# Four conditional layers on one core: order of score tiles, last layer and first FFN product, and the engine of two masked key copies

## The chip, the cores and the metric

One core of a Trainium2 chip. The metric is the device time of one execution in microseconds. The kernel is written by hand for each engine: every engine has its own list of instructions in a fixed order, and semaphores are the only order between the lists.

## The reference, cut to what matters

The input x has 128 sequences of 32 tokens with 128 channels. Four layers follow each other, each added to its own input, and each with a choice that depends on the sequence:

```python
x = x + L0(x)   # pooling: softmax over tokens of tanh(x W1 + b1) v, with one of three masks per sequence
x = x + L1(x)   # attention, 16 heads of 8 channels: dense with a bias or sparse, by sequence
x = x + L2(x)   # FFN 128 -> 512 -> 128 with relu; low-rank correction of one of 8 experts per sequence
x = x + L3(x)   # FFN 128 -> 512 (gelu) -> 128; 32 of the output channels by one of 16 experts
```

Two details are needed later. The keys have a bias: K = x Wk^T + bk. And a head's scores are the products of its 8 query channels with its 8 key channels:

```python
scores = einsum('bhqd,bhkd->bhqk', Q, K) * scale
```

## The kernel before, in words

The 4096 tokens are worked on in 8 blocks of 512 (NBLK = 8, TOK = 512; 16 sequences in a block, four quarters g = 0 to 3 of 128 tokens). Channels lie on the partitions, tokens on the free axis. Weight and data of the larger products are split into a high and a low part, so that each such product is three matmuls (`parts3`, L658 to L664: high times high, low weight times high data, high weight times low data).

The lists of the engines are software-pipelined. One step `step_of(n, last)` holds, for the block n, the attention (scores, softmax, weighting of the values, output projection); for the block n-1 the FFN of layer 2 (`low`, `hidden`, `hidden_expert`, `out2`, `out2_turned`) and the first product of layer 3 (`fc1`); for the block last = n-2 the last product of layer 3 (`final`, four quarters) and its store; and for the block n+1 layer 0 (`scorer_in`, `scorer_out`, `pooling`) and the query and key projections (`queries`, `keys`). Step 1 has no `last` and step 7 no next block; they are written out, steps 2 to 6 are one loop. What stands before step 1 is block 0 and the preparation of weights (TensorE's `expert_wo` products among it); what stands after step 7 is the tail.

Masked keys. The four heads of a group share 32 partitions, and the product of the scores is made for the four at once on tiles of 32x32. So that each head sees only its own 8 channels, there are four copies of the keys, kb[:, h, :] for h = 0 to 3, each the projected keys plus bias, times a column of zeros and ones (C_HEAD). In the kernel before VectorE makes all four, out of the PSUM region pA0, with one instruction each (`keys`, L1051 to L1055). In the loop, copy 0 comes after x2 (`x2`, L1089) and before the low half of x2 (`x2_low`, L1093), and copies 1 to 3 come after it. The first instruction of the next step on VectorE is `mask_low` (L1105 to L1109), then the evacuation of the first score quarter (`score_max`, L1061, and its maximum, L1064).

ScalarE, in the second half of a step: the Gelu table, `ffn_out`, `queries` (L448: the query projection plus bias out of pA1), `gelu` 0, `x2_high` (L478: the high half of x2), `gelu` 1 to 3 (L469); then the next step with the Exp table, the scorer's tanh, `values` (L454), `token_major` (L487) and the exponentials (L461).

Scores. There is one place in PSUM for one quarter of scores (`score_cols`), so `scores(n, g)` waits until VectorE has evacuated quarter g-1 (sc_sb). VectorE adds the bias, GpSimd subtracts the row maximum (L342), ScalarE takes the exponential, VectorE transposes (`turn`, L1070), and TensorE weighs the values with it (`weigh`, L650); `weigh(n, 2)` needs the first two quarters normalised (on_sb), as they share PSUM.

The first FFN product has four chunks c, each of six matmuls: `hidden` (three) and `hidden_expert` (three). Chunk 3 uses the PSUM bank of chunk 0 again and waits for ScalarE's relu of it.

TensorE's list in a step is thus: `low`, `scorer_in`, `values`, `final` 0, `scores` 0, `token_major`, `scorer_out`, `final` 1, `scores` 1, `final` 2, `scores` 2, `final` 3, `scores` 3, `weigh` 0, chunk 0, `weigh` 1, chunks 1 and 2, `weigh` 2, chunk 3, `weigh` 3, then `out2` 0 to 3 with `pooling` between the last two, `attn_out`, `out2_turned`, `queries`, `keys`, `fc1` 0 to 3. VectorE's `result` (L1123) adds all four quarters of `final`, and stands between `turn` 1 and `score_max` 3.

GpSimd, besides the subtraction: the copies of the expert rows for `final` (`expert_weights`, L368), `biased_x3` (L357) and `biased_x1` (L350). SyncE issues all transfers; in a step the store of a block, the loads of x, and 16 per-row weights for `out2` (L273), each once the group that it overwrites has been used.

## Time and profile before

| what | value |
|---|---|
| runs | 283.79, 284.65, 295.37 us (median 284.65) |
| the profiled execution | 281.79 us, span 280.0 us |
| granted TensorE clock, mean | 0.994 of full speed |
| TensorE busy | 247.5 us (88%) |
| VectorE busy | 201.9 us (72%) |
| ScalarE busy | 132.3 us (47%) |
| GpSimd busy | 105.5 us (38%) |
| DMA | 48.80 MB, 174 GB/s in the mean |

The span goes from the first to the last instruction of the profiled execution. Busy times are sums of recorded instructions; TensorE's products overlap in part, so a busy TensorE is not one at its peak, and the distance from start to start of neighbouring products tells more than their lengths. In the rows below an arrow in brackets gives the idle time ahead of an instruction and what ended it.

### The profile page before, as it was taken

The page shows a single profiled execution, that of the slowest core. Times are in us where ns is not written, and L with a number is a line of the kernel's source. Part 1 is how long each engine was busy: PE and PEld are TensorE (multiplying, and loading weights), DVE is VectorE, ACT ScalarE, POOL GpSimd, SP SyncE. Part 2 cuts the span into 40 slices and gives each one's busy share as a digit, 9 for nine tenths or more (in the row PEclk, how much of TensorE's full clock was granted, in tenths as well). Part 3 has the DMA queues.
Part 4 walks back from the last instruction along what each step waited for, and adds up shares of the span by engine and source line. Part 5 has one row for each costly group of instructions (what it writes and reads, how often), then busy time and mean ns, then how long its engine had stood idle before and what let it go on. Part 6 is the DMA issues. An engine that isn't in the chain of part 4 may idle for free.

```text
span 280.0 us, 13447 instructions
## 1 busy us (share of the span) xinstructions
PE 247.5 (88%) x5226; PEld 177.3 (63%) x5226; DVE 201.9 (72%) x397; ACT 132.3 (47%) x221; POOL 105.5 (38%) x203
## 2 busy tenths in 40 slices
PE   0088999867999899999999999999999999999965
PEld 0053644445867677768776877687768776668945
DVE  2983898799588866987698769886988699451031
ACT  3041174345358352935293529352945293526131
POOL 6060682317321632164216421642164216410350
PEclk9999799999999999999999999999999999999999
DMA  5969834477577715774576347744774676077511
GB/s 166 349 149 230 178 111 118 126 229 224 182 225 239 198 65 148 226 196 145 150 221 216 125 148 214 226 124 142 218 213 140 204 241 196 2 211 239 158 40 40
DMA packets 35953, 48.80 MB, mean 174 GB/s; under 512 B 11201, under 2 KB 16065, under 8 KB 35794
## 3 DMA queue, kind: packets, MB, share of 16 engines
q1 hardware_dynamic: 35922, 48.38, 59.4%
q8 instruction: 21, 0.34, 0.5%
q14 instruction: 10, 0.08, 0.1%
HBM read 44.17 MB, written 4.19 MB: 173 GB/s over the span
## 4 chain that ended last, share of the span: by engine, by line
PE 73%; DVE 10%; issue 5%; DMA 4%; POOLq 3%; POOL 1%; SPq 1%; ACT 1%; DVEq 0%
PE pB L709 9%; PE pB L660 7%; PE pB L664 6%; PE pB L661 6%; PE pB L742 5%; PE pV L650 4%; DMA ffn_s<-ffn_w_dram 4%; PE pX L635 4%; PE pB L777 3%; PE pV L656 3%; PE pX L660 3%; PE pX L664 3%; DVE sc L1061 3%; PE pX L661 3%; PE pB L778 3%
## 5 line engine op out<-in xcount | busy, mean ns | idle before, releaser
L368 POOL COPY rw<-e3t_s 128x128 f32 x128 | 38.7, 303 | 52.0 <-issue 42.6
L342 POOL TENSOR_TENSOR sc<-sc,rmax 128x512 f32<-128x512 f32 x32 | 33.6, 1051 | 58.1 <-DVE rmax L1064 57.9
L461 ACT ACTIVATE ex<-sc 128x512 f32<-128x512 f32 x32 | 20.1, 628 | 27.5 <-POOL sc L342 27.5
L742 PE MATMUL pB<-rw,hT 128*32 128x128 f32 x960 | 32.7, 275 | 0.3 <-issue 0.3
L709 PE MATMUL pB<-rw,hT 128*32 128x128 f32 x896 | 28.1, 274 | 0.7 <-issue 0.7
L742 PEld LDWEIGHTS pB<-rw,hT 128*32 128x32 f32 x960 | 25.0, 109 | 4.4 <-issue 3.7
L660 PE MATMUL pB<-x_h,ffn_h 128*128 128x512 f32 x50 | 22.8, 456 | 3.4 <-DVE x_h L1115 2.4
L709 PEld LDWEIGHTS pB<-rw,hT 128*32 128x32 f32 x896 | 24.0, 110 | 2.2 <-issue 1.9
L1061 DVE SCALAR_TENSOR_TENSOR sc<-pX,bias 128x512 f32<-128x512 f32 x32 | 21.7, 678 | 4.9 <-PE pX L635 4.6
L1054 DVE TENSOR_SCALAR kb<-pX,bqk,cols_s 128x512 f32<-128x512 f32 x32 | 24.2, 800 | 0.7 <-PE pX L664 0.7
L1070 DVE STREAM_TRANSPOSE pt<-ex 128x512 f32<-128x512 f32 x32 | 22.3, 696 | 1.6 <-ACT ex L461 1.6
L465 ACT ACTIVATE hT<-pB 128x512 f32<-128x512 f32 x28 | 16.6, 594 | 14.1 <-PE pB L664 13.5
L1064 DVE TENSOR_REDUCE rmax<-sc 128x16 f32<-128x512 f32 x32 | 21.9, 686 | 1.1
L635 PE MATMUL pX<-kb,qs 32*32 32x128 f32 x1024 | 16.7, 279 | 5.6 <-DVE sc L1061 4.1
L664 PE MATMUL pB<-x_l,ffn_h 128*128 128x512 f32 x50 | 20.8, 415 | 0.1
L454 ACT ACTIVATE vb<-pV 32x512 f32<-32x512 f32 x32 | 20.1, 629 | 1.3 <-PE pV L622 0.7
L661 PE MATMUL pB<-x_h,ffn_l 128*128 128x512 f32 x50 | 19.7, 394 | 0.0
L1045 DVE TENSOR_TENSOR x1T<-pX,xT 128x512 f32<-128x512 f32 x8 | 5.5, 687 | 19.7 <-PE pX L602 19.7
L650 PEld LDWEIGHTS pV<-vb,pt 128*32 128x32 f32 x1024 | 11.6, 111 | 12.6 <-issue 11.0
L357 POOL TENSOR_TENSOR x3b<-x3T,fbias 128x512 f32<-128x512 f32 x8 | 8.4, 1051 | 29.2 <-DVE x_l L1117 29.2
L635 PEld LDWEIGHTS pX<-kb,qs 32*32 32x32 f32 x1024 | 8.3, 102 | 15.0 <-issue 14.8
L469 ACT ACTIVATE hT<-pB,cols_s 128x512 f32<-128x512 f32 x15 | 10.3, 687 | 14.7 <-PE pB L664 14.7
(185 smaller groups left out, 504.0 us busy)
## 6 DMA issues: line engine op xcount, KB each, us to landing
rw<-w_d SPq DMA_DIRECT2D x128, 256.0 KB, 3.0
rw<-fc2t_dram SPq DMA_DIRECT2D x4, 768.0 KB, 13.8
xT<-xt_dram SPq DMA_DIRECT2D x8, 256.0 KB, 2.9
xN<-xn_dram SPq DMA_DIRECT2D x8, 256.0 KB, 2.6
w_d<-rw SPq DMA_DIRECT2D x4, 512.0 KB, 3.2
out_dram<-o_s SPq DMA_DIRECT2D x7, 256.0 KB, 2.6
e3t_s<-e3t_dram SPq DMA_DIRECT2D x1, 1024.0 KB, 11.5
ffn_s<-ffn_w_dram SPq DMA_DIRECT2D x1, 896.0 KB, 11.0
```

The source lines that it names most:

```text
L342: pool.tensor_tensor(sc[:, g % 2, :, :], sc[:, g % 2, :, :], rmax[:, g % 2, :].unsqueeze(2).to_broadcast([P, H, S]), ALU.subtract).then_in ...
L368: pool.tensor_copy(rw[:, r, :, SHARED:D], e3t_s[:, bass.ds(e, 1), :, :].rearrange("p o c n -> p (o c) n"))\
L635: last = mm(score_cols[S * q:S * q + S, H4 * hg:H4 * hg + H4, :], qs[k, tok], kb[k, :, tok], start=True, stop=True)
L650: last = mm(pV[S * h4:S * h4 + S, at_col:at_col + w], pt[:, g % 2, h, :], vb[:, g, h, :, :], start=True, stop=True)
L660: mm(ps, w[0], x[0], start=start, stop=False)
L661: mm(ps, w[1], x[0], start=False, stop=False)
L664: return mm(ps, w[0], x[1], start=False, stop=stop)
L709: last = mm(ps[S * q:S * q + S, P * g:P * g + P], of[:, c, tok], rw2[:, Q4 * g + q, c, :], start=(c == 0), stop=(c == FC - 1))
L742: last = mm(ps[S * q:S * q + S, P * g:P * g + P], hT[:, c, tok], rw[:, Q4 * g + q, c, :], start=(c == 0), stop=(c == FC - 1))
L1054: ts(kb[:, h, :], pA0[:, :], bqk[:, 1:2], cols_s[:, C_HEAD + h:C_HEAD + h + 1], ALU.add, ALU.mult).then_inc(k_sb, 1)
L1061: stt(sc[:, g % 2, :, :], score_cols, SCALE, bias[:, bass.ds(t, 1), :].to_broadcast([P, H, S]), ALU.mult, ALU.add).then_inc(sc_sb, 1)
L1070: dve.transpose(pt[:, g % 2, :, :], ex[:, g % 2, :, :]).then_inc(pt_sb, 1)
```

## The change

Three things are changed.

- Masked keys: copies 0 and 1 are made by ScalarE (`keys`, right behind `queries`): Identity with a scale per partition (the C_HEAD column) and a bias per partition. For this the bias has to be masked as well: a new tile bkm = C_HEAD x bk, made once by GpSimd. VectorE makes copies 2 and 3, after a wait for both of ScalarE's (ka_sb), between `x2` and `x2_low`; nothing of the keys is left after `x2_low`.
- Order of scores and last layer: each `scores(n, g)` stands ahead of `final(last, g)`, and `token_major` and `scorer_out` follow `final` 0.
- First FFN product: in the loop and in step 7 all four chunks stand in one run between `weigh` 1 and `weigh` 2. In step 1 chunk 0 stays behind `scores` 1, and chunks 1 to 3 are one run in the same place.

```diff
@@ gpsimd, preparation
+            pool.tensor_tensor(bkm[:, :], cols_s[:, C_HEAD:C_HEAD + H4], bqk[:, 1:2].to_broadcast([P, H4]),
+                               ALU.mult).then_inc(bqk_sb, 1)
             pool.wait_ge(wqk_sb, 1)
@@ scalar
+            def keys(i):
+                at(act, k_ps, i + 1)
+                for h in range(2):
+                    act.activation(kb[:, h, :], pA0[:, :], ACT.Identity, bias=bkm[:, h:h + 1],
+                                   scale=cols_s[:, C_HEAD + h:C_HEAD + h + 1]).then_inc(ka_sb, 1)
...
-            act.wait_ge(bqk_sb, HG)
+            act.wait_ge(bqk_sb, HG + 1)
...
             expert_wo(0)
+            keys(0)
             queries(0)
...
             queries(1)
+            keys(1)
             x2_high(0)
...
                     queries(n + 1)
+                    keys(n + 1)
                 gelu(n - 1, 0)
@@ tensor
-                at(pe, k_sb, H4 * i)
+                at(pe, k_sb, 2 * i)
+                at(pe, ka_sb, 2 * i)
...
-                    at(pe, k_sb, H4 * (i + 1))
+                    at(pe, ka_sb, 2 * (i + 1))
+                    at(pe, k_sb, 2 * (i + 1))
...
                 values(n)
+                scores(n, 0)
                 if last is not None:
                     final(last, 0)
-                scores(n, 0)
-                if last is not None:
                     token_major(last)
                 if next_block:
                     scorer_out(n + 1)
-                if last is None:
-                    scores(n, 1)
+                scores(n, 1)
+                if last is not None:
+                    final(last, 1)
+                else:
                     hidden(n - 1, 0)
                     hidden_expert(n - 1, 0)
-                if last is not None:
-                    final(last, 1)
-                    scores(n, 1)
+                scores(n, 2)
                 if last is not None:
                     final(last, 2)
-                scores(n, 2)
+                scores(n, 3)
                 if last is not None:
                     final(last, 3)
-                scores(n, 3)
                 weigh(n, 0)
-                if last is not None:
-                    hidden(n - 1, 0)
-                    hidden_expert(n - 1, 0)
                 weigh(n, 1)
-                hidden(n - 1, 1)
-                hidden_expert(n - 1, 1)
-                hidden(n - 1, 2)
-                hidden_expert(n - 1, 2)
+                for c in range(1 if last is None else 0, FC):
+                    hidden(n - 1, c)
+                    hidden_expert(n - 1, c)
                 weigh(n, 2)
-                hidden(n - 1, 3)
-                hidden_expert(n - 1, 3)
                 weigh(n, 3)
@@ vector
-            def keys(i, heads=range(H4)):
-                at(dve, k_ps, i + 1)
+            def keys(i, heads=(2, 3)):
+                at(dve, ka_sb, 2 * (i + 1))
...
                     x2(n)
-                    keys(n + 1, (0,))
+                    keys(n + 1)
                     x2_low(n)
...
-                if next_block:
-                    keys(n + 1, range(1, H4))
```

## Rows read from the trace of the kernel before

**Rows 1.** Table by stretches, one loop turn: length, busy of each engine (instructions), clock, DMA.

```profile
170.59:198.65 28.06, 27.50 (x648) 20.62 (x648) 23.04 (x45) 15.48 (x27) 10.87 (x22) 1.00 0.58 177
```

**Rows 2.** Timeline, TensorE, one loop turn: start, length, line, operation, idle ahead.

```profile
169.37 0.39 PE L660 MATMUL pB<-x_h,ffn_h 128*128 128x512 f32 x1
...
169.83 0.40 PE L664 MATMUL pB<-x_l,ffn_h 128*128 128x512 f32 x1
...
170.52 1.16 PE L622 MATMUL pV<-attn_s,x1T 128*128 128x128 f32 x8
171.61 1.08 PE L742 MATMUL pB<-rw,hT 128*32 128x128 f32 x32
172.62 0.52 PE L635 MATMUL pX<-kb,qs 32*32 32x128 f32 x32
...
173.92 1.10 PE L742 MATMUL pB<-rw,hT 128*32 128x128 f32 x32
...
178.50 0.51 PE L635 MATMUL pX<-kb,qs 32*32 32x128 f32 x32 [0.39 <-DVE sc L1061]
178.94 0.47 PE L650 MATMUL pV<-vb,pt 128*32 128x36 f32 x32
179.34 0.50 PE L660 MATMUL pB<-x_h,ffn_h 128*128 128x512 f32 x1
...
180.92 0.47 PE L650 MATMUL pV<-vb,pt 128*32 128x36 f32 x32
...
186.38 0.47 PE L650 MATMUL pV<-vb,pt 128*32 128x36 f32 x32
186.69 2.83 PE L709 MATMUL pB<-rw,hT 128*32 128x128 f32 x96
```

**Rows 3.** Timeline, ScalarE, the same turn.

```profile
165.73 0.69 ACT L448 ACTIVATE qs<-pX,bqk 128x512 f32<-128x512 f32 x1 [1.57 <-PE pX L664]
167.49 0.69 ACT L469 ACTIVATE hT<-pB,cols_s 128x512 f32<-128x512 f32 x1 [1.08 <-PE pB L664]
168.08 0.62 ACT L478 ACTIVATE x_h<-x2T 128x512 fp32r<-128x512 f32 x1
...
174.72 0.60 ACT L487 ACTIVATE x3n<-pB 128x512 f32<-128x512 f32 x1
176.19 0.63 ACT L461 ACTIVATE ex<-sc 128x512 f32<-128x512 f32 x1 [0.87 <-POOL sc L342]
```

**Rows 4.** Timeline, VectorE, the same turn.

```profile
168.73 0.95 DVE L1093 TENSOR_TENSOR x_l<-x2T,x_h 128x512 fp32r<-128x512 f32 x1 [0.51 <-ACT x_h L478]
169.60 2.23 DVE L1054 TENSOR_SCALAR kb<-pX,bqk,cols_s 128x512 f32<-128x512 f32 x3
...
177.08 0.70 DVE L1070 STREAM_TRANSPOSE pt<-ex 128x512 f32<-128x512 f32 x1
177.71 0.65 DVE L1061 SCALAR_TENSOR_TENSOR sc<-pX,bias 128x512 f32<-128x512 f32 x1
...
179.62 0.65 DVE L1123 TENSOR_TENSOR o_s<-pB,x3n 128x512 f32<-128x512 f32 x1
```

**Rows 5.** Groups by form (busy us, mean ns), then one line's lengths (ns min/median/max).

```profile
L465 ACT ACTIVATE hT<-pB 128x512 f32<-128x512 f32 x28 | 16.6, 594 | 14.1 <-PE pB L664 13.5
...
L448 ACT ACTIVATE qs<-pX,bqk 128x512 f32<-128x512 f32 x8 | 5.5, 688 | 17.1 <-PE pX L664 17.1
...
L1093 DVE TENSOR_TENSOR x_l<-x2T,x_h x7: 683/939/950, 55.3 to 224.9; 128x512 fp32r<-128x512 f32 x7
```

**Rows 6.** Timeline, GpSimd, the same turn.

```profile
168.09 1.04 POOL L350 TENSOR_TENSOR x1b<-x1T,bo_eff 128x512 f32<-128x512 f32 x1
```

**Rows 7.** Timeline, SyncE's queue, the same turn.

```profile
164.56 18.21 SPq L273 DMA_DIRECT2D rw<-w_d  x16
```

**Rows 8.** Timeline, ScalarE and TensorE, step 1.

```profile
54.45 0.62 ACT L478 ACTIVATE x_h<-x2T 128x512 fp32r<-128x512 f32 x1
...
69.92 0.47 PE L650 MATMUL pV<-vb,pt 128*32 128x36 f32 x32 [0.67 <-DVE on L1079]
```

More of the change, by code:

```diff
@@ L100, in cond_resid_kernel @@
         bqk = sb("bqk", [P, 2])
+        bkm = sb("bkm", [P, H4])
         oh_e = sb("oh_e", [P, E2])
@@ L212, in cond_resid_kernel @@
         bqk_sb = sem("bqk_sb")
+        ka_sb = sem("ka_sb")
         ld_rw2 = [sem("ld_rw2_%d" % g) for g in range(G)]
@@ L1156, in _ @@
             x2(0)
-            keys(1, (0,))
+            keys(1)
             x2_low(0)
-            keys(1, range(1, H4))
             def step_of(n, last, next_block=True):
```

## Prediction

> **What bounds the kernel now.** I read the page first, whose engine table puts TensorE far above the others, and then the table by stretches: one turn of the loop, from one value projection to the next, lasts 28.06 us; TensorE's records fill 27.50 of them, VectorE's 23.04, ScalarE's 15.48 [rows 1]. So a turn is a list of TensorE's work laid end to end, and what can be won is the few places where its list has holes, or where it pays for a change between kinds of product. The timeline of TensorE in one turn (tile n, from 170.52) shows these [rows 2]. The last score quarter starts at 178.50 after 0.39 of waiting for VectorE's evacuation of the quarter before. The first FFN product stands in three runs, split by value-weighting steps; a run of six products takes 1.58 (179.34 to 180.92), while products inside a run follow each other every 0.23 (169.37 to 169.83 for two). Six of these are 1.38, so each run costs 0.20 extra. The loop makes five such turns (n = 2 to 6); before and after them stands one step each with the same changes (n = 1 and n = 7).
>
> What the change can win in a turn is thus bounded: 0.39 of waiting, two runs fewer at 0.20, and some smaller holes (the records leave 28.06 - 27.50 = 0.56 uncovered in all, the 0.39 among them). 0.56 + 0.40 is about 1.0 us a turn, 7 us over seven steps. More than that cannot come out of it.
>
> **Keys: two heads leave VectorE for ScalarE.** Today VectorE makes the four masked copies, one before the low half of x2, three after it (169.60, 2.23 for three, so one each (2.23 - 0.80)/2 = 0.72) [rows 4]. Afterwards ScalarE makes two, between the query activation and the first GELU, and VectorE waits for both before it makes its own two; the low half of x2 comes behind these. Queued behind ScalarE's pair are the first GELU, then the high half of x2; queued behind VectorE's wait is the low half, on which the third product of `low` on TensorE waits.
>
> The price of one such activation is not in the trace. From below it is the activation without any per-partition operand, 0.594; the one with a bias per partition takes 0.688 [rows 5]. From above I take the VectorE form with both operands, 0.80. A pair is thus 1.2 to 1.6 us; I take 1.4, two of the row nearest to it (bias, 512 columns, out of PSUM).
>
> The skill prices the scale as well: the Trainium skill, "ScalarE: Activation LUTs", section "What ACT_TABLE_LOAD costs", says that each per-partition pointer operand adds about 93 ns and that back-to-back activations overlap by about as much. The step from 0.594 to 0.688 agrees with the first half; by both halves a pair would be about 1.47 (estimate from that page), and the sum would be 0.07 us a turn worse.
>
> The timing, on the turn shown: the query activation runs from 165.73 for 0.69, to 166.42 [rows 3]. The key product is three products (3 x 0.23) behind the query product, so it is ready then. ScalarE's pair ends at 167.8. The first GELU, at 167.49 now, starts 0.3 later, and all of ScalarE behind it, up to the token-major copy that ends at 174.72 + 0.60, is 0.3 later too, since that stretch of ScalarE has no gaps. The high half of x2 (168.08, 0.62) ends at 169.0 instead of 168.7. VectorE's two copies start at 167.85 and end at 167.85 + 0.72 + 0.80 = 169.37; the low half follows. It took 0.95 at 168.73 because GpSimd's addition ran beside it until 169.13 [rows 4, 6]: over its executions it takes 0.683 at the least and 0.939 in the median [rows 5]. Starting at 169.35 it is clear of that addition, so 0.69: end at 170.05 instead of 169.68. The third product of `low` stood at 169.83; it now waits until 170.10, and a weight load that waits is no longer hidden by the product before. I add about 0.1 for this, half of the 0.20 that a run's two ends cost. **A new wait of 0.4 us** on TensorE: the value projection at 170.92 instead of 170.52.
>
> **Scores ahead of the last layer's quarters.** From there the new order by the row distances [rows 2]: value projection 1.09 (170.52 to 171.61), quarter of the last layer 1.01 (171.61 to 172.62), score quarter 0.44 (178.50 to 178.94), the transposes with the next tile's scorer 173.92 - 172.62 - 0.44 = 0.86. Scores 0 at 172.01 instead of 172.62; the last layer's quarter 0 at 172.45; transposes 173.46; scores 1 at 174.32; quarter 1 at 174.76; scores 2 at 175.77; quarter 2 at 176.21; scores 3 at 177.22 at the earliest. VectorE is ready for the first one because two key copies (1.44) no longer stand ahead of its masking of `low`. But scores 3 needs score quarter 2 evacuated, which VectorE does behind the transposition of the first exponential, and that exponential sits on ScalarE behind the token-major copy, at 175.32 + 0.3 = 175.62. So: exponential 0.63 [rows 3] to 176.25, transposition 0.63 (177.08 to 177.71), evacuation 0.65 [rows 4]: 177.55 with the short way between engines. **The old hole of 0.39 becomes one of 0.33**, in the same place, now set by ScalarE instead of VectorE's own backlog. Quarter 3 at 177.99, first weighting at 179.0.
>
> VectorE's result addition now waits for quarter 3 (end about 179.05; it started at 179.62 without waiting), and the fourth evacuation waits behind it. That is hidden: it still starts 0.57 earlier than now, so all that stands behind it on VectorE comes that much earlier too, while the third weighting is asked for later than now and the fourth 0.46 earlier (below).
>
> **The FFN product in one run.** Weightings 0 and 1 at 179.0 and 179.4 (0.40 each, 178.94 to 179.34); the transposition that the second needs ends about 178.9. 24 products: 24 x 0.23 + 0.20 = 5.72 from 179.8, to 185.52. Weighting 2 takes 0.40, weighting 3 takes 0.31 (186.38 to 186.69), and the second FFN product starts at 186.23 instead of 186.69: **0.46 us a turn sooner**. What follows up to the next `low` is unchanged, in TensorE's order and in what releases it. The per-row weights that it needs are no limit: SyncE's queue issues a turn's 16 transfers from 164.56 on within 18.21 us [rows 7], by 182.8, so the last one leaves 3.4 us before the product begins, and only the product's last quarter needs it.
>
> **The rest.** GpSimd's one extra product (128x4, before its part of the projection weights) costs between 0 and the 1.04 of its 128x512 addition [rows 6], once; GpSimd is waiting there for ScalarE's copy, so I take 0. In the first tile the two key copies on ScalarE stand beside TensorE's preparation products; 0. In step 1 ScalarE's pair pushes the high half of x2 (54.45) back by the whole 1.4, for no GELU stands there, and `low` with it; against this stand the wait of 0.67 ahead of the third weighting at 69.92 [rows 8], two runs fewer (0.40) and the earlier evacuations. I take -0.3, with bounds of -1 and +1. In the last step the same sums as a turn, but its long wait for the exponentials stays: -0.3.
>
> Sum: 5 x -0.46 - 0.3 - 0.3 = -2.9. The profiled execution took 281.79 us (a span of 280.0 and 1.8 around it), so 278.9 for its like. The median of the runs shown, 284.65, lies 2.9 above it; against that median the forecast is 281.7.
>
> **The rivals.**
> *More is won.* If ScalarE's pair hides (1.2 us and an overlap with the query activation), the low half of x2 ends near 169.85, the wait at `low` shrinks to 0.1, scores 3 waits 0.1, and a turn gains 0.9 to 1.0: with seven steps -6.5, 278.2. For it: VectorE, 5.0 us idle in a turn now (28.06 - 23.04) [rows 1], has 1.4 more. Against: the pair, VectorE's two copies and the low half stand strictly one behind the other, and the first exponential hangs on ScalarE.
> *Nothing is won.* Wait and gain cancel: the pair takes 1.9 us instead of 1.4, both terms that hang on it (the wait at `low`, the first exponential) grow by 0.5, and the 0.46 is gone: about 284.5. For it: neither the double-operand activation nor a VectorE wait on ScalarE in that place has a row.
> *Slower.* The same chain, beyond that point. Place: from ScalarE's pair through the first GELU to the token-major copy and first exponential, and through VectorE's copies to `low`. Break-even is a pair of 1.9 us; each further 0.5 us costs 0.5 a step, 3.5 over seven. At a pair of 2.9 us, were the activation with a scale operand twice as slow as the one with a bias, the kernel would take 291. Against it: 0.594 and 0.688 lie close, and VectorE pays 0.80 for both operands. The Trainium skill, "ScalarE: Activation LUTs", section "Rules for kernel authors", tells to put additions and multiplications on VectorE rather than ScalarE. That speaks against this move, but the rows of this kernel put the two within 0.11 us.
>
> **How the numbers follow.** Forecast as above (a gain of 0.2 to 0.8 a step): 0.60. More: 0.18, of which most lies near the 2% line. Nothing: 0.14. Slower: 0.08, half of it over 2%. 2% is 5.7 us, about what a measurement of this kernel can tell from no change; only the better half of the first rival reaches it, with a little from the forecast's own spread and from the runs' (283.79 to 295.37): 0.12 faster, 0.83 within, 0.05 slower. The range goes from the first rival's 278 to somewhat past the second's 284.5, as the runs differ by that: 278 to 286.
>
> **What would show it right or wrong.** Right: a turn of about 27.6 us; a new wait of 0.3 to 0.5 on TensorE ahead of the third product of `low`, released by VectorE; ScalarE's key activations near 0.7 each; a hole of some 0.3 ahead of scores 3; 24 FFN products without a break; the result addition waiting some 0.1 to 0.3 for quarter 3. Wrong: a key activation over 0.95, the first exponential no earlier than now, or TensorE waiting ahead of a weighting or of the per-row weights.

## The result and the profile after

The changed kernel takes 288.17 us in the median of ten runs (286.14 to 295.59); the kernel before took 284.67 beside it. The ratio is 1.0135, with a 95% interval of 1.0092 to 1.0178. (A ratio uses only the runs within 1.5% of each kernel's fastest, so it can differ from the quotient of two medians, the more so where a kernel has few runs.) The difference is under 2%, but it is a loss, and the forecast was a gain: 288.2 lies outside the range of 278 to 286. The profiled execution took 288.1 us, with a span of 286.3, against 280.0 before. These two lie 6.3 us apart and the medians 3.5, because the profiled execution of the kernel before (281.79) is one of its faster ones.

From the page of the changed kernel, the engines' busy time and the granted clock in 40 slices:

```profile
PE 251.5 (88%) x5226; PEld 182.6 (64%) x5226; DVE 191.5 (67%) x381; ACT 142.7 (50%) x237; POOL 105.4 (37%) x204
...
PEclk9999799957899999999999999999999999999979
```

The work moved as planned: VectorE went from 201.9 to 191.5 us, ScalarE from 132.3 to 142.7. New is the dip of the clock in the ninth to eleventh slices. It lies ahead of the loop, so I cut both timelines at each block's value projection:

| part of the span (us) | before | changed | difference | forecast |
|---|---|---|---|---|
| head (block 0) and step 1 | 54.10 | 58.53 | +4.43 | -0.3 |
| first loop turn | 29.83 | 31.72 | +1.89 | -0.46 |
| next three turns, each | 28.06 | 27.85 | -0.21 | -0.46 |
| last turn | 27.63 | 27.41 | -0.22 | -0.46 |
| step 7 and tail | 53.8 | 54.6 | +0.8 | -0.3 |

With what stands ahead of block 0's value projection (30.45 and 30.50) they add up to +6.3, the difference of the spans. The loss is not in the later turns, where nearly all of the prediction's working was spent, but in two places: step 1, to which it gave one sentence, and the first turn, which it priced like the others. By stretches (columns as in [rows 1]), the changed kernel in step 1, in the first turn, in a later one, and between two products inside the first turn:

```profile
59.00:72.00 13.00, 11.06 (x252) 7.50 (x252) 9.64 (x16) 5.36 (x9) 5.00 (x8) 0.63 0.73 214
...
89.03:120.75 31.72, 27.71 (x652) 20.94 (x648) 22.03 (x43) 16.75 (x29) 10.81 (x22) 1.00 0.53 156
148.60:176.46 27.86, 27.29 (x652) 20.85 (x648) 21.80 (x43) 16.76 (x29) 10.82 (x22) 1.00 0.59 177
...
97.10:101.75 4.66, 2.44 (x127) 1.92 (x126) 2.79 (x6) 0.63 (x1) 1.74 (x4) 1.00 0.73 216
```

The kernel before, by the same stretches, in step 1:

```profile
59.00:72.00 13.00, 9.34 (x257) 6.47 (x258) 12.21 (x26) 6.35 (x12) 7.10 (x15) 1.00 0.77 228
```

In this part of step 1 the granted clock is 0.63 in the mean where it was 1.00. In the first turn it is 1.00, and TensorE stands still for 4.0 us, in a turn with as many instructions as the later one. The timeline of TensorE in the changed kernel: `low` ahead of step 1, parts of the FFN product and scores in it, the first turn, and a later turn (from 176.46):

```profile
54.12 0.40 PE L679 MATMUL pX<-lowp_l,wqk_h 128*128 128x512 f32 x1
56.67 0.60 PE L675 MATMUL pB<-x_h,ffn_h 128*128 128x512 f32 x1 [2.15 <-ACT x_h L488]
...
58.22 0.80 PE L679 MATMUL pB<-x_l,ffn_h 128*128 128x512 f32 x1 [0.53 <-DVE x_l L1100]
...
65.19 0.63 PE L679 MATMUL pB<-x_l,ffn_h 128*128 128x512 f32 x1
65.62 0.63 PE L675 MATMUL pB<-lowp_h,ffn_h 128*128 128x512 f32 x1
...
68.57 0.51 PE L650 MATMUL pX<-kb,qs 32*32 32x128 f32 x32 [1.04 <-DVE sc L1068]
...
70.60 0.63 PE L676 MATMUL pB<-x_h,ffn_l 128*128 128x512 f32 x1
71.03 0.63 PE L679 MATMUL pB<-x_l,ffn_h 128*128 128x512 f32 x1
...
74.21 0.39 PE L676 MATMUL pB<-lowp_h,ffn_l 128*128 128x512 f32 x1
74.44 0.40 PE L679 MATMUL pB<-lowp_l,ffn_h 128*128 128x512 f32 x1
...
97.11 0.49 PE L757 MATMUL pB<-rw,hT 128*32 128x128 f32 x9 [1.61 <-issue]
...
101.76 0.32 PE L665 MATMUL pV<-vb,pt 128*32 128x36 f32 x10 [2.21 <-issue]
...
175.20 0.39 PE L676 MATMUL pB<-x_h,ffn_l 128*128 128x512 f32 x1
175.68 0.50 PE L679 MATMUL pB<-x_l,ffn_h 128*128 128x512 f32 x1
176.10 0.43 PE L595 MATMUL pB<-xT,attn_s 128*32 128x128 f32 x8
176.46 1.16 PE L636 MATMUL pV<-attn_s,x1T 128*128 128x128 f32 x8
...
179.98 0.53 PE L650 MATMUL pX<-kb,qs 32*32 32x128 f32 x32
...
183.53 0.51 PE L650 MATMUL pX<-kb,qs 32*32 32x128 f32 x32 [0.39 <-DVE sc L1068]
183.97 1.08 PE L757 MATMUL pB<-rw,hT 128*32 128x128 f32 x32
184.87 0.78 PE L665 MATMUL pV<-vb,pt 128*32 128x36 f32 x64
185.57 0.50 PE L675 MATMUL pB<-x_h,ffn_h 128*128 128x512 f32 x1
...
191.35 0.77 PE L665 MATMUL pV<-vb,pt 128*32 128x36 f32 x64
192.06 1.19 PE L724 MATMUL pB<-rw,hT 128*32 128x128 f32 x36
```

The same places in the kernel before, `low` ahead of step 1 and the first turn:

```profile
55.21 0.48 PE L660 MATMUL pB<-x_h,ffn_h 128*128 128x512 f32 x1 [0.68 <-ACT x_h L478]
...
91.92 0.42 PE L635 MATMUL pX<-kb,qs 32*32 32x128 f32 x7 [0.80 <-issue]
...
103.11 2.16 PE L709 MATMUL pB<-rw,hT 128*32 128x128 f32 x68 [0.50 <-issue]
```

Three things are to be seen. Ahead of step 1, `low` waits 2.15 us for the high half of x2 and 0.53 for the low one; before, these were 0.68 and nothing. After that wait, products that are free to follow each other do so every 0.43 us (65.19 to 65.62); from about 74 on, every 0.23 (74.21 to 74.44): the lower and the upper level of the clock, 1.2 and 2.4 GHz. The lower level does not last all that time: by the granted clock it stands from about 57 to 67, is gone from 67 to 70.5 (a score quarter at 68.57 takes 0.51 again), and comes back, behind a wait of 1.04, from 70.5 to 74. In the first turn two gaps of 1.61 and 2.21 us end on "issue", that is, on nothing that another engine did; they lie 127 products apart, one of them inside a run of equal products for one quarter, the other inside a weighting. In the later turn the hole ahead of scores 3 is still 0.39, and the FFN product runs through from 185.57 to 191.35.

The timeline of ScalarE in the same later turn, changed kernel:

```profile
172.01 1.45 ACT L457 ACTIVATE kb<-pX,bkm,cols_s 128x512 f32<-128x512 f32 x2
173.35 0.69 ACT L479 ACTIVATE hT<-pB,cols_s 128x512 f32<-128x512 f32 x1
...
181.09 0.63 ACT L471 ACTIVATE ex<-sc 128x512 f32<-128x512 f32 x1
```

The timeline of VectorE there:

```profile
173.49 1.53 DVE L1061 TENSOR_SCALAR kb<-pX,bqk,cols_s 128x512 f32<-128x512 f32 x2 [0.41 <-ACT kb L457]
174.94 0.68 DVE L1100 TENSOR_TENSOR x_l<-x2T,x_h 128x512 fp32r<-128x512 f32 x1
...
180.78 0.69 DVE L1068 SCALAR_TENSOR_TENSOR sc<-pX,bias 128x512 f32<-128x512 f32 x1 [0.22 <-PE pX L650]
181.50 0.69 DVE L1071 TENSOR_REDUCE rmax<-sc 128x16 f32<-128x512 f32 x1
182.10 0.70 DVE L1077 STREAM_TRANSPOSE pt<-ex 128x512 f32<-128x512 f32 x1
182.73 0.65 DVE L1068 SCALAR_TENSOR_TENSOR sc<-pX,bias 128x512 f32<-128x512 f32 x1
...
185.12 0.69 DVE L1130 TENSOR_TENSOR o_s<-pB,x3n 128x512 f32<-128x512 f32 x1 [0.40 <-PE pB L757]
```

The chain from ScalarE's pair through VectorE's two copies and the low half to the product at 175.68 has no slack, as forecast. Ahead of scores 3 the order on VectorE is evacuation 1, maximum 1, then the transposition at 182.10; the exponential that it transposes started at 181.09.

### The profile page after: what moved, and what is told of

Same layout as the page of the kernel before. It is cut to its first block, busy times and chain, and to the rows that moved or that the text cites. A ratio compares the mean times of both kernels' runs of the same rounds, so it can differ in the third digit from the quotient of the medians.

```text
span 286.3 us, 13456 instructions
## 1 busy us (share of the span) xinstructions
PE 251.5 (88%) x5226; PEld 182.6 (64%) x5226; DVE 191.5 (67%) x381; ACT 142.7 (50%) x237; POOL 105.4 (37%) x204
## 4 chain that ended last, share of the span: by engine, by line
PE 65%; DVE 9%; ACT 8%; issue 7%; SPq 6%; DMA 5%; DVEq 0%; ACTq 0%
PE pB L724 9%; PE pB L679 6%; PE pB L757 6%; PE pB L675 6%; PE pB L676 5%; PE pX L650 4%; DMA ffn_s<-ffn_w_dram 4%; PE pV L665 4%; ACT kb L457 4%; PE pB L792 3%; PE pV L636 3%; PE pB L793 3%; DVE sc L1068 3%; PE pV L671 3%; PE pX L616 3%
## 5 line engine op out<-in xcount | busy, mean ns | idle before, releaser
L757 PE MATMUL pB<-rw,hT 128*32 128x128 f32 x960 | 32.6, 275 | 2.0 <-issue 1.6
L724 PE MATMUL pB<-rw,hT 128*32 128x128 f32 x896 | 27.4, 274 | 0.0
L675 PE MATMUL pB<-x_h,ffn_h 128*128 128x512 f32 x50 | 22.2, 445 | 4.6 <-DVE x_h L1122 2.4
L679 PE MATMUL pB<-x_l,ffn_h 128*128 128x512 f32 x50 | 22.4, 448 | 1.0 <-DVE x_l L1100 0.5
L676 PE MATMUL pB<-x_h,ffn_l 128*128 128x512 f32 x50 | 20.6, 413 | 0.0
L1130 DVE TENSOR_TENSOR o_s<-pB,x3n 128x512 f32<-128x512 f32 x7 | 4.8, 692 | 18.4 <-PE pB L757 18.4
```

The source lines that it names most:

```text
L675: mm(ps, w[0], x[0], start=start, stop=False)
L676: mm(ps, w[1], x[0], start=False, stop=False)
L679: return mm(ps, w[0], x[1], start=False, stop=stop)
L724: last = mm(ps[S * q:S * q + S, P * g:P * g + P], of[:, c, tok], rw2[:, Q4 * g + q, c, :], start=(c == 0), stop=(c == FC - 1))
L757: last = mm(ps[S * q:S * q + S, P * g:P * g + P], hT[:, c, tok], rw[:, Q4 * g + q, c, :], start=(c == 0), stop=(c == FC - 1))
```

## The experiments

Lengths in us from the profiled executions, cut as above; the ratio is to the kernel before on the same chip (medians of that kernel there: 283.6 to 284.9; blank where the runs gave none). "Gaps" is the sum of the first turn's gaps on issue of at least 0.3 us.

| kernel | head + step 1 | first turn (gaps) | later turn | median | ratio [95%] |
|---|---|---|---|---|---|
| before | 54.10 | 29.83 (1.30) | 28.06 | 284.67 | |
| changed | 58.53 | 31.72 (3.82) | 27.85 | 288.17 | 1.0135 [1.0092, 1.0178] |
| e1_head | 54.00 | 32.51 (3.04) | 27.86 | 286.44 | 1.0104 [1.0040, 1.0167] |
| e2_delay | 56.84 | 29.27 (0.53) | 28.08 | 287.23 | 1.0154 [1.0075, 1.0234] |
| e3_keys | 56.95 | 29.04 (0.60) | 28.43 | 287.10 | 1.0129 [1.0080, 1.0177] |
| e4_order | 54.15 | 31.57 (2.20) | 28.19 | 288.83 | 1.0172 [1.0087, 1.0258] |
| e5_split | 54.67 | 29.68 (0.83) | 28.37 | 286.51 | 1.0011 [0.9956, 1.0067] |
| e6_run | 53.75 | 29.60 (1.50) | 27.93 | 283.45 | 0.9861 [0.9788, 0.9933] |
| e7_ahead | 53.73 | 29.43 (0.88) | 28.69 | 289.36 | |
| e8_fewer | 54.27 | 29.65 (1.76) | 27.87 | 284.96 | 0.9886 [0.9842, 0.9931] |
| e9_best | 55.54 | 30.54 (2.26) | 28.03 | 284.45 | 1.0032 [0.9967, 1.0097] |
| e10_low | 53.69 | 32.40 (3.29) | 27.53 | 283.87 | 0.9982 [0.9930, 1.0035] |
| e11_after | 56.33 | 33.12 (3.68) | 27.86 | 290.19 | 1.0260 [1.0169, 1.0351] |
| e12_before | 55.75 | 28.75 (0.31) | 28.07 | 289.29 | |
| e13_hold | 56.85 | 30.84 (2.78) | 27.53 | 283.55 | 0.9938 [0.9889, 0.9986] |
| e14_afterhold | 58.70 | 30.38 (1.97) | 27.86 | 289.09 | 1.0157 [1.0088, 1.0226] |
| e15_runhold | 53.93 | 29.46 (0.39) | 27.88 | 285.01 | 0.9995 [0.9951, 1.0039] |
| e16_run | 54.56 | 29.30 (1.21) | 27.89 | 283.90 | 0.9993 [0.9948, 1.0038] |
| e17_hold | 55.23 | 30.44 (2.59) | 27.51 | 282.49 | 0.9965 [0.9918, 1.0013] |
| e18_low | 54.00 | 32.66 (3.56) | 27.52 | 284.63 | 0.9867 [0.9799, 0.9935] |

**The head.** e1_head is the changed kernel with ScalarE's pair moved behind the high half of x2, and VectorE's two copies behind the low half, ahead of step 1 only:

```diff
             queries(1)
-            keys(1)
             x2_high(0)
+            keys(1)
...
             x2(0)
-            keys(1)
             x2_low(0)
+            keys(1)
```

> The changed kernel with one thing put back: between block 0 and step 1, ScalarE makes the high half of x2 ahead of its two key copies, and VectorE the low half ahead of its two. The loop is untouched. Theory A (the loss is one wait in step 1: TensorE stands 2.15 and 0.53 us ahead of the products of `low` behind ScalarE's key pair, falls to the lower clock level until about 73 us, and the loop starts 4.5 us late): the first product of `low` is back near 55.2, the granted clock stays at the upper level through step 1, the loop's first value projection comes at 84.5 or a little sooner, and the kernel takes about 5 us less than the changed one, some 1 us less than the kernel before. Rival B (the loss is the loop's first turn, 31.7 us instead of 29.9, with 3.8 us of issue gaps in place of 1.3, and the tail): these stay, and the kernel gains no more than 2 us on the changed one.

e2_delay has nothing of the change; it puts three idle copies on ScalarE into the kernel before, in the place where the pair came to stand:

```diff
             queries(1)
+            for _ in range(3):
+                act.activation(pad[:, TOK * _:TOK * _ + TOK], ffn_s[:, W_I:W_O], ACT.Copy)
             x2_high(0)
```

> The kernel before with nothing of the change, but with three idle 128x512 copies on ScalarE (about 1.6 us) ahead of the high half of x2 between block 0 and step 1; they compute nothing that is used. Theory A: the wait alone does it. TensorE stands some 2 us longer ahead of `low`, its clock falls to the lower level for most of step 1, and the loop starts about 3 to 4.5 us later than in the kernel before, twice the delay put in or more. Rival C (the wait costs what it lasts and no more, and step 1's own holes absorb it, as the prediction has it): clock at the upper level, loop start at most 1 us later.

With the pair moved back, head and step 1 take 54.00, as in the kernel before (54.10). The whole kernel stays behind (286.44 where about 1 us less than the kernel before was expected), as the rival's part, the first turn, is still there. The bare delay costs 2.7 (56.84), somewhat less than the 3 to 4.5 expected. Its timeline of TensorE at `low`:

```profile
55.75 0.47 PE L663 MATMUL pB<-x_h,ffn_h 128*128 128x512 f32 x1 [2.25 <-ACT x_h L479]
```

Its table by stretches, in step 1:

```profile
58.00:72.00 14.00, 10.54 (x244) 7.14 (x244) 11.93 (x23) 6.39 (x11) 6.37 (x12) 0.76 0.73 212
```

The wait is the changed kernel's, 2.25 against 2.15 us, and the clock that follows is 0.76 without any other edit, though here it falls only at 62, behind a further wait of 1.52. e17_hold (below), where `low` waits only 0.69, adds a case of its own: TensorE waits for a transfer instead, and the lower level stands from about 61 to 67.5:

```profile
59.33 0.43 PE L596 MATMUL pB<-xT,attn_s 128*32 128x128 f32 x8 [2.07 <-DMA xT<-xt_dram]
```

So the head's loss is the wait ahead of `low` and the clock behind it. By the mean granted clock between `low` and the end of step 1, TensorE ran 13.6 us at the lower level in the changed kernel and e14_afterhold, and 6.7 to 6.9 in e2_delay, e3_keys, e11_after and e17_hold; in the 14 executions without a wait of 2 us there, it ran 0 to 3.6. How long the lower level lasts thus differs: head and step 1 took 58.53 and 56.33 in two executions of the changed kernel (and 58.70 in e14_afterhold). The part also scatters by other waits. In e12_before (55.75) and e9_best (55.54) TensorE waits 1.50 and 1.79 us for per-row weights late in step 1, in e13_hold (56.85) 1.67, besides a gap of 0.91 on issue. So it is the rows that show the cause, and not the difference of two such lengths.

**Which part costs what.** e3_keys is the change without its two new orders on TensorE; e4_order has both orders, with all four key copies left on VectorE in their old places:

> Of the change the key copies alone (two on ScalarE, two on VectorE, placed as in the changed kernel); TensorE's order of scores, last layer and first FFN product as before. Theory A: the lower clock in step 1 again and the loop start 4 us late, so slower than the kernel before by 3 to 5 us. In the loop the new wait of 0.4 us ahead of the third product of `low` against earlier evacuations: a turn of 28.0 to 28.4 us. Rival B: clock and loop start as before; the loss belongs to the order.

> Of the change the two orders alone (scores ahead of the last layer's quarters, first FFN product in one run); the four key copies on VectorE as before. Theory A: no wait in the head, clock as before, loop start within 0.5 us of before; a turn of 27.6 to 27.8 us for two runs fewer (0.4); so faster than the kernel before by 1 to 3 us. Rival B: issue gaps of 3 to 4 us in the loop's first turn come with the new order of the instructions, whatever the head does, and take the gain of the turns away: as the kernel before or slower.

The keys alone bring the head's loss (56.95, with the same wait of 2.15 us) and leave the first turn alone (29.04); the orders alone do the reverse (54.15 and 31.57). Theory A had expected 27.6 to 27.8 for a later turn of e4_order. In the later turns the keys alone cost 0.37 and the orders alone 0.13, though both together gain 0.21. The reason stands in the timeline of e4_order, a later turn:

```profile
147.33 0.51 PE L637 MATMUL pX<-kb,qs 32*32 32x128 f32 x32 [0.49 <-DVE kb L1048]
...
153.44 0.51 PE L637 MATMUL pX<-kb,qs 32*32 32x128 f32 x32 [0.52 <-DVE sc L1055]
```

With four copies on VectorE, scores 0 now comes too early for the last of them. Splitting the keys removes that wait (no later turn of the changed kernel has it); neither edit is worth its own sum.

The orders were then parted. e5_split is e1_head with the FFN product in its three runs again; e6_run is the kernel before with the one run alone, and e7_ahead with scores ahead of the last layer's quarters alone:

```diff
                 weigh(n, 0)
-                if last is not None:
-                    hidden(n - 1, 0)
-                    hidden_expert(n - 1, 0)
                 weigh(n, 1)
-                hidden(n - 1, 1)
...
+                for c in range(1 if last is None else 0, FC):
+                    hidden(n - 1, c)
+                    hidden_expert(n - 1, c)
                 weigh(n, 2)
```

> e1_head with the first FFN product split again as in the kernel before (chunk 0 between weightings 0 and 1, chunks 1 and 2, weighting 2, chunk 3, weighting 3); scores stay ahead of the last layer's quarters, keys stay on two engines. Theory D (the loop's first turn is late because TensorE's instructions come in pieces that the first pass has to wait for: the gaps named issue lie 127 products apart; small products use a piece up in some 3 us, an FFN chunk of six products lasts 1.4, and the one run collects all small products in front): issue gaps in the first turn fall from 3.0 us to 1.5 or less, first turn 30.0 to 30.5, later turns 28.2 (two more runs). Rival E (the gaps come with the scores' new place or with the longer code, whatever the FFN product does): first turn still 31.5 or more.

> The kernel before with the one run of the first FFN product alone; scores, last layer and keys as before. Theory D: first gap of the loop's first turn as before (0.8), the second larger and ahead of weighting 1 or 2 (1 us or more), first turn 30.5 to 31.5; later turns 27.6 to 27.8 (two runs fewer, 0.4); the kernel within 1 us of before. Rival E: first turn as before, 29.8, and the kernel 2 us faster.

> The kernel before with the scores ahead of the last layer's quarters alone; FFN product split, keys on VectorE. Theory D: first turn within 0.5 us of before's 29.8. Later turns 28.1 to 28.6: the scores wait for VectorE's fourth key copy (0.5 in the run with both orders), the rest as before. The kernel 1 to 3 us slower than before. Rival E: first turn 31 or more.

First turns: 29.68, 29.60 and 29.43, all like the kernel before; for e6_run theory D had expected 30.5 to 31.5, and missed. Gaps of 3 us and more come only where both orders stand together and the keys are split (changed, e1_head, e10_low, e11_after, e18_low). The line is not sharp: e4_order, with both orders, has 2.20, and e9_best, with the one run and the old order of scores, 2.26. In the later turns the one run alone gains 0.13 to 0.17 and scores ahead alone loses 0.63. With scores ahead and the keys split the same one run gains 0.51 (e5_split to e1_head). The timeline of e6_run, a later turn, shows what it costs alone:

```profile
151.61 0.47 PE L650 MATMUL pV<-vb,pt 128*32 128x36 f32 x32 [0.34 <-DVE pt L1064]
```

With chunk 0 gone from between weightings 0 and 1, weighting 1 waits for VectorE's transposition; e1_head has no such wait. That e6_run came out 1.4% faster did not hold up: on another chip the same kernel, e16_run, was level.

> The kernel before with the FFN product in one run alone, a second time, on the chip of the three others. If its first result (0.986 [0.979, 0.993]) stands for 0.13 us a turn and no loss in head or first turn, it should be -1 us by its parts, a ratio near 0.996; the rest of that result was the scatter between executions of one kernel. Rival: it is 0.986 again, and the one run brings 3 to 4 us of which the turns show only 1.

**The first turn.** e8_fewer is e1_head with a quarter of the bytes in block 1's per-row weight transfers:

```diff
-                    sp.dma_start(rw2[:, r, :, :].rearrange("p c d -> p (c d)"),
-                                 w2_d[bass.ds(e, 1), :, :].rearrange("e p n -> p (e n)")).then_inc(ld_rw2[g], 16)
+                    k = 1 if isinstance(i, int) and i == 1 else FC
+                    sp.dma_start(rw2[:, r, 0:k, :].rearrange("p c d -> p (c d)"),
+                                 w2_d[bass.ds(e, 1), :, 0:k * D].rearrange("e p n -> p (e n)")).then_inc(ld_rw2[g], 16)
```

> e1_head, with the 16 transfers of block 1's per-row weights cut to a quarter of their bytes (the other three chunks of block 1 keep block 0's weights, so block 1's second FFN product is computed with mixed weights). These transfers are under way in the loop's first turn. Theory D with the transfers as the cause (the instructions come over the same DMA engines): issue gaps in the first turn fall from 3.0 us to under 1, first turn 28.5 to 29.5, the kernel 2 to 3 us faster than e1_head. Rival G (the fetch has its own pace, whatever else moves): gaps and first turn as in e1_head, 32 us.

The gaps fell from 3.04 to 1.76 and the turn from 32.51 to 29.65. This kernel leaves bytes out; the next ones only shift them. e14_afterhold is the changed kernel with SyncE holding the last two groups until block 2's scores are done; e13_hold is the same on e10_low (below), e15_runhold on e6_run:

```diff
             for g in range(G):
+                if g == 2:
+                    sp.wait_ge(sc_ps, G * 3)
                 expert_weights2(1, g)
```

> The changed kernel with nothing but that hold. Theory: first turn 29.5 to 30.5 us instead of 31.7 to 33.1, everything else as in the changed kernel, head and step 1 together still 56 to 58.5 us; ratio to the kernel before about 1.005 to 1.012. Rival: first turn unchanged, ratio 1.013 to 1.026 as the changed kernel had.

> The kernel before with the FFN product in one run alone, plus that hold. Its first turn had 1.5 us of issue gaps without the hold (29.6 us). Theory: 28.2 to 29.2 us, later turns 27.9, about 1 us faster than without the hold. Rival: 29.6 us, no difference from the kernel without the hold.

> The changed kernel with the high half of x2 ahead of ScalarE's key pair everywhere and the low half ahead of VectorE's two copies in the loop (as in the run before last), and now with SyncE holding the last two groups of block 1's per-row weight transfers until the scores of block 2 are done, so that they don't run while the loop's first turn fetches its instructions. Theory (the first turn's stalls are instruction pieces that arrive late beside these transfers): issue gaps of the first turn fall from 3.3 to 1.5 us or less, first turn 29.5 to 30.5 us instead of 32.4, later turns 27.5 as without the hold, kernel 1 to 2% faster than the kernel before. Rival (the pieces come late whatever the transfers do): first turn stays at 32 us or more, kernel level with the kernel before; the hold could only add a wait ahead of the second FFN product's last quarters in the first turn.

> The kernel with both halves of x2 placed early and with the held transfers, a second time, beside the same kernel without the hold. Theory (transfers beside the fetch lengthen the first turn's stalls): first turn 30 to 31 us again (it was 30.84), ratio to the kernel before 0.990 to 0.998. Rival (the first look was chance, as with the one run of the FFN product): first turn 32 us or more, or a ratio of 0.998 to 1.005.

> The same kernel without the hold, a second time. Theory: first turn 32 to 33 us (it was 32.40), later turns 27.5, ratio 0.996 to 1.002, some 1.5 us behind the kernel with the hold. Rival: first turn within 0.5 us of the kernel with the hold.

In e14_afterhold the transfers are gone from the stretch between the two gaps (DMA share 0.26, against 0.73 in the changed kernel), and the gaps are shorter but there. Its table by stretches, between the two gaps:

```profile
97.48:101.33 3.84, 2.44 (x127) 1.92 (x126) 3.06 (x5) 1.14 (x2) 1.95 (x5) 1.00 0.26 67
```

Its timeline of TensorE, the two gaps:

```profile
97.49 0.49 PE L759 MATMUL pB<-rw,hT 128*32 128x128 f32 x9 [0.56 <-issue]
...
101.33 0.32 PE L667 MATMUL pV<-vb,pt 128*32 128x36 f32 x10 [1.41 <-issue]
```

The first turn is 30.38 instead of 31.72 and 33.12. The pair e17_hold and e18_low, one chip, gives 30.44 against 32.66, and e13_hold and e10_low 30.84 against 32.40. The gaps themselves fell by 1.7 to 1.9, 1.0 and 0.5 us (and 1.3 in e8_fewer); 2.0 to 2.8 us of them stay without the transfers, where the theory had expected 1.5 or less (e13_hold). The turns differ by more where the clock fell as well: behind a gap of 1.4 to 2.5 us, the first turns of e1_head, e4_order, e10_low, e11_after and e18_low have a mean granted clock of 0.95, all others 1.00. For e15_runhold the theory missed: its gaps fell from 1.21 and 1.50 to 0.39, but 1.19 stands in step 1 instead, and its turn (29.46) did not follow. And e14_afterhold's ratio of 1.016 shows no gain that the measurement can tell.

**What the gaps are.** The DMA records name the cause. The page of the changed kernel lists a queue that carries instructions:

```profile
q8 instruction: 21, 0.34, 0.5%
```

That is 21 packets of 16 KB. Five of them start in the first turn and none in a later one. Every gap on issue of at least 0.3 us in step 1 and the first turn, 43 in the 20 traces, ends 1.2 to 1.6 us after a packet of this queue has landed. So TensorE waits there for the next piece of its instructions, as theory D said.

The second gap can then be added up, where two lie some 127 products apart. From the moment TensorE goes on behind the first, 1.3 to 2.7 us pass until the next packet starts, 0.9 to 1.5 until it has landed, and 1.2 to 1.5 until TensorE goes on again. That is 4.4 to 4.9 us in the six executions with both orders and all transfers, and 3.6 to 4.1 in the four where transfers were held or cut. Meanwhile TensorE has work for 2.44 us where both orders stand with the keys split, for then all these products are small; for 3.08 with the one run and the scores in their old place (e9_best, e16_run), with short waits among them; and for 4.0 to 4.1 where a chunk of the FFN product lies between (e5_split, e7_ahead). In e4_order the work took 3.79, at the lower level of the clock. What is left is the gap: 4.65 less 2.44 is the 2.21 of the changed kernel, 3.84 less 2.43 the 1.41 of e14_afterhold.

**Moving the pair off `low`.** e9_best and e10_low start from e1_head and, in the loop, put the high half of x2 ahead of the first GELU and the low half ahead of VectorE's copies; e9_best also has the old order of scores. In e10_low:

```diff
                     queries(n + 1)
                     keys(n + 1)
-                gelu(n - 1, 0)
-                if next_block:
                     x2_high(n)
+                gelu(n - 1, 0)
...
                     x2(n)
-                    keys(n + 1)
                     x2_low(n)
+                    keys(n + 1)
```

> The kernel before with the one run of the first FFN product (as e6_run), and the keys on two engines so that nothing waits for them: between block 0 and step 1 both halves of x2 ahead of the key copies (as e1_head), in the loop on ScalarE queries, key pair, high half of x2, first GELU, and on VectorE x2, low half, key pair. Scores and last layer in the order before. If the new wait ahead of `low` (0.4 in the trace of the changed kernel) and VectorE's four key copies ahead of the scores were the two things left, a turn is 27.2 to 27.6 us, the first turn at most 1.8 longer than the later ones, no clock loss in step 1; the kernel 3 to 5 us faster than before. If moving the keys has a cost of its own in the loop, a turn stays at 27.9 as in e6_run.

> e1_head with both halves of x2 ahead of GELU and VectorE's key pair in the loop too; both new orders. Theory: a turn loses the wait of 0.36 ahead of `low`: 27.4 to 27.6 instead of 27.86. The first turn, with both orders, is 3 to 5 us longer than the later ones, as in three runs so far. The kernel between 2 us faster and 1 us slower than before. If the first turn is at most 2 us longer, the instruction gaps are chance, not the order's.

e9_best missed its 27.2 to 27.6: a later turn takes 28.03, hardly less than before, with the same wait of 0.34 ahead of weighting 1 as e6_run. Put side by side with e10_low, scores ahead of the last layer's quarters is worth 0.50 a turn once the keys are out of its way.

e10_low's later turns take 27.53, 0.53 less than before and 0.32 less than in the changed kernel: the wait ahead of the third product of `low` is gone. Its first turn keeps the stalls (32.40), which takes back most of that. With the hold on top (e13_hold, expected 1 to 2% faster, and e17_hold) it is 0.994 and 0.997 of the kernel before, with medians of 283.55 against 283.57 and of 282.49 against 284.82; without it (e10_low, e18_low) 0.998 and 0.987, with 283.87 and 284.63. By these the hold itself can't be told in the whole time. Either version beats the changed kernel clearly; against the kernel before the gain, 0.2 to 1.3%, is at the edge of what these runs can tell.

**The two kernels again.** e11_after and e12_before are the changed kernel and the kernel before once more:

> The changed kernel again, on the same chip as the three beside it. Expected: head and step 1 together near 58.5 us (57.5 to 59) with a stretch at the lower clock level, first turn 3 to 5 us longer than the later ones, turns of 27.85; the slowest of the four.

> The kernel before again, one look on the same chip. Expected: head and step 1 together near 54.1 us, first turn at most 2 us longer than the later ones, turns of 28.06. Its end differs from run to run, if the guess is right that the wait for the last block's per-row weights in the tail (0.2 to 2.5 us in the runs so far) is what its scatter comes from.

e11_after has both losses again, the head's smaller than expected (56.33). e12_before, the same code as before, took 289.29 in its one execution, with 55.75 in head and step 1 where 54.1 was expected. Its timeline of TensorE in the tail:

```profile
268.37 1.08 PE L709 MATMUL pB<-rw,kb 128*32 128x128 f32 x32 [2.65 <-DMA rw<-w_d]
```

It waits 2.65 us for a transfer of the last block's per-row weights where the first profile waited 0.21. The changed kernel waited 0.51 and 0.42 there, and versions of it up to 2.47 (e4_order), so the +0.8 of the first table's last line is not put down to the change.

## Why the prediction was wrong

**Bounds of a turn, and its pieces.** Sound in kind, but for the step on scores 3 below. ScalarE's pair took 1.45 us against 1.4, and the first GELU started 1.34 behind it. The Trainium skill, "ScalarE: Activation LUTs", section "What ACT_TABLE_LOAD costs", led to an estimate of 1.47, and this trace agrees with its 1.45. The new wait at `low` is 0.25 (175.20 to 175.68 where 0.23 is usual) plus 0.1 behind it, about 0.35 against 0.4. The FFN product took 5.78 against 5.72. The result addition waited 0.40 against 0.1 to 0.3.

**The step on scores 3 failed.** The prediction put the hole at 0.33, "now set by ScalarE instead of VectorE's own backlog". ScalarE's exponential came as forecast (4.63 behind the value projection, forecast 4.70), but VectorE was not free to transpose it: scores 1 at 179.98, evacuation 1 at 180.78, maximum 1 at 181.50, transposition at 182.10, 0.38 after the exponential's end. The sum had left out VectorE's evacuation and maximum of quarter 1, which stand ahead of that transposition. Scores 3 came 7.07 behind the value projection, not 6.63. Shorter quarters and weightings gave part of that back, and a turn gained 0.21, not 0.46.

**The step on step 1 failed, and costs most.** "In step 1 ScalarE's pair pushes the high half of x2 (54.45) back by the whole 1.4 [...]. I take -0.3, with bounds of -1 and +1." The push was seen and its length was right (x2's high half at 55.90 instead of 54.45). What failed is the expectation that step 1's holes absorb it. TensorE was idle for 2.15 us ahead of `low`, and step 1's value projection came 2.13 later behind block 0's than before; then products ran at the lower clock level, and step 1 itself took 2.30 longer. The sum had no term for the clock. Head and step 1 lost 4.43 in the profiled execution, 2.2 in the second, 2.7 under the bare delay, all against the first profile of the kernel before; its second (e12_before) took 1.65 longer there than its first. The row for the wait was in the trace: `low` waited for this very half before (0.68, at 55.21).

**The first turn was priced as a turn.** "The loop makes five such turns", each at -0.46. The first one differs: it has 1.30 us of issue gaps in the first profile of the kernel before too (0.31 in e12_before), and both orders together raise them to 3.8 and 3.7 in the changed kernel, because small products use up a piece of instructions in 2.44 us when the next takes 4.65 to come. No step of the prediction looked at that turn by itself.

**The rivals.** "Slower" had a chance of 0.08 and a mechanism that was not the one: its break-even was a pair of 1.9 us, and the pair took 1.45. The loss came through a door that no rival had.

**What stays open.** That the lower clock level came behind the wait is shown; why it lasted 13.6 us in two executions and 6.7 to 6.9 in four is not. Nor is it shown why the packet of instructions starts later, 1.9 to 2.7 us instead of 1.3 to 1.4, while other transfers run in a kernel with both orders; with one order it is later in only some. 127 products and 126 weight loads lie between the gaps. The Trainium skill, "Advanced Engine Details and Errata", section "ISA Cache", says that instructions are held in lines of 16 KB, 256 instructions, 128 KB on TensorE. The trace agrees: the packets have 16 KB, and the 253 are within three of the 256. By that page a turn's 1,300 instructions are some 81 KB (an estimate), which would stay, and later turns have no such packets and no such gaps.

## What to carry to other kernels

An edit repeated in every step has to be priced in the step that is written out and in the loop's first turn by themselves: there the same instruction stands behind other work, and here these two places lost 6.3 us in the profiled execution while the four later turns won 0.85. Before putting work on an engine with time to spare, look at what comes next in its list: here the next item released TensorE's next product, and moving the pair one place back brought the head to 54.0 again. Two edits that seem separate should be tried apart and together, since the keys alone cost 0.37 a turn, the orders alone 0.13, and both together gained 0.21.

## What the runs showed of the hardware

- In six executions a wait of 2.07 to 2.25 us in front of TensorE, for ScalarE or for a transfer, was followed by 6.7 to 13.6 us at the lower clock level (products every 0.43 us instead of every 0.23) before the end of step 1; in 14 executions without it there were 0 to 3.6 us. In the changed kernel the level rose again after 10 us and fell once more behind a wait of 1.04.
- On the loop's first pass TensorE stood still for 0.3 to 2.5 us at places 126 or 127 products, or a multiple of that, apart, with no engine to wait for. Each such stall ended 1.2 to 1.6 us after a 16 KB packet of TensorE's instructions had landed, and later passes had neither packets nor stalls. With the data transfers moved away from there, two stalls fell from 1.61 and 2.21 to 0.56 and 1.41 us.
- One kernel's executions differ by up to 2.4 us in how long TensorE waits for the last block's per-row weights (0.21 and 2.65 in the kernel before).
